# The distance-weighted product of the second layer, from full-precision passes to three split products

## The edit

AT and msg are held as high and low parts as well. ScalarE rounds AT's masked chunks to the high part (`AT_high`, the first one ahead of `hidden`, the others behind it) and makes msg's high part with its relu. GpSimd subtracts for AT's low part (`AT_low`), after the addition to xk and ahead of the next root. VectorE makes msg's low part in one operation ahead of the maskings. TensorE's product becomes `mm3` by chunk, each waiting for its low part. The new tiles lie over the first eight slots of adj, not five, so eight slots are reloaded; the raw weights move, and one load of ebc goes ahead of the reload.

```diff
+            ATp = pair("AT", [P, C, N])
+            msgp = pair("msg", [P, C, D])
-        WSLOTS = 5
+        WSLOTS = 8
...
-            return (b + RING - WSLOTS) % RING + WSLOTS
+            return (b + 2 * RING - WSLOTS) % RING + WSLOTS
...
             sp.wait_ge(s_gate, GATES * B)
+            sp.wait_ge(s_ebcC, 16)
+            load_ebc(1, 1, s_ebcC)
             with sp.Fori(0, WSLOTS) as i:
                 sp.dma_start(adj[:, i], adj_t[i].rearrange("(c p) i -> p c i", p=P)).then_inc(s_adj2, 16)
-            sp.wait_ge(s_ebcC, 16)
-            load_ebc(1, 1, s_ebcC)
...
-            def relu_msg(b):
-                pool.wait_ge(s_msgb, b + 1)
-                pool.tensor_tensor(gate[:], zero[:], zero[:], ALU.add)
-                pool.tensor_scalar(msg[:], msg[:], 0.0, None, ALU.max).then_inc(s_msgr, 1)
+            def AT_low(b):
+                for c in range(C):
+                    pool.wait_ge(s_ah, C * b + c + 1)
+                    pool.tensor_tensor(ATp[1][:, c, :], AT[:, c, :], ATp[0][:, c, :].bitcast(F32),
+                                       ALU.subtract).then_inc(s_al, 1)
...
-                relu_msg(t)
                 if not last:
                     make_xb(t + 1)
+                AT_low(t)
+                if not last:
                     root(1, t + 1, na)
                     x1_low(t + 1, 1 - p)
...
+            def AT_high(b, c):
+                act.wait_ge(s_A, C * b + c + 1)
+                act.copy(ATp[0][:, c, :], AT[:, c, :]).then_inc(s_ah, 1)
...
                     act.activation(AT[:, c, :], bank[DIST[c]][:], ACT.Exp).then_inc(s_exp, 1)
+                act.wait_ge(s_msgb, t + 1)
+                if not first:
+                    act.wait_ge(s_nmp, t)
+                act.activation(msgp[0][:], msg[:], ACT.Relu).then_inc(s_mh, 1)
+                AT_high(t, 0)
                 if not last:
                     hidden(t + 1)
+                for c in range(1, C):
+                    AT_high(t, c)
                 if not first:
                     x2_t(t - 1)
...
                 if not last:
                     make_h0(t + 1)
+                dve.wait_ge(s_mh, t + 1)
+                dve.scalar_tensor_tensor(out=msgp[1][:], in0=msg[:], scalar=0.0, in1=msgp[0][:].bitcast(F32),
+                                         op0=ALU.max, op1=ALU.subtract).then_inc(s_msgr, 1)
                 for c in range(C):
                     if c == 2 and not first:
                         finish_x2(t - 1)
...
-                pe.wait_ge(s_A, C * (t + 1))
                 pe.wait_ge(s_msgr, t + 1)
                 for c in range(C):
-                    ins = mm(bank[2][:], msg[:, c, :], AT[:, c, :], c == 0, c == C - 1)
+                    pe.wait_ge(s_al, C * t + c + 1)
+                    ins = mm3(bank[2][:], [m[:, c, :] for m in msgp], [a[:, c, :] for a in ATp], c == 0, c == C - 1)
                 ins.then_inc(s_nmp, 1)
```

More of the change, by code:

```diff
@@ L285, in build @@
         s_adj = sem("s_adj")
+        s_ah = sem("s_ah")
+        s_al = sem("s_al")
+        s_mh = sem("s_mh")
         s_adj2 = sem("s_adj2")
@@ L480, in raw @@
         def raw(at, n):
-            return adj[:, WSLOTS:WSLOTS + 3].rearrange("p s c n -> p (s c n)")[:, at:at + n]
+            first = at < 12 * D
+            slot = B - 3 if first else B - 2
+            at = at if first else at - 12 * D
+            return adj[:, slot:slot + 2].rearrange("p s c n -> p (s c n)")[:, at:at + n]
         SPLITS = ((w1p, 0), (conv2p, 12 * D), (conv1p, 2 * D), (whhp, 3 * D), (wihp, 6 * D))
```

## The program it belongs to

```python
h = relu(_bn(_conv1d(xc, conv1_w, 0), ...))      # 1 tap
h = _bn(_conv1d(h, conv2_w, 8), ...)             # 17 taps
x_conv = relu(h + xc)
s = x @ w_se.T + b_se
sq = sum(s * s, axis=-1)
A = exp(-(sq[:, :, None] + sq[:, None, :] - 2 * einsum('bnd,bmd->bnm', s, s))) * mask   # mask = adj
msg = relu(x @ w_msg.T + b_msg)
x_nmp = einsum('bnm,bmd->bnd', A, msg)           # <- the product that changes
gi = concat([x_conv, x_nmp]) @ w_ih.T + b_ih     # then a gated unit (GRU) with x
```

## The kernel as it stood

| | us |
|---|---|
| profiled execution | 857.27 |
| its span | 855.5 |
| TensorE (PE) busy | 816.4 (95%) |
| VectorE (DVE) busy | 681.6 (80%) |
| ScalarE (ACT) busy | 441.5 (52%) |
| GpSimd (POOL) busy | 365.2 (43%) |
| the stretch 60 to 530 us: PE / DVE / ACT / POOL busy | 465.9 / 375.1 / 176.0 / 164.0 |
| one subtraction for a low part on GpSimd, 128 x 512 | 1.374 each |
| the message product on TensorE, 128 records | 57.6 |

### Its profile

How to read it: one execution, slowest core, us unless ns; L and a number is a source line. 1 busy time by engine, 2 the same in 40 slices (tenths; PEclk the granted TensorE clock), 3 DMA queues, 4 the chain that set the end, 5 groups by cost and what they waited for, 6 DMA issues and landing times.

```text
span 855.5 us, 15290 instructions
## 1 busy us (share of the span) xinstructions
PE 816.4 (95%) x4577; PEld 620.0 (72%) x4577; DVE 681.6 (80%) x1756; ACT 441.5 (52%) x855; POOL 365.2 (43%) x419
## 2 busy tenths in 40 slices
PE   9899999999999999999999998868899999999995
PEld 7668768768778778778778676767867767676663
DVE  5958779779779779779679678699689999668896
ACT  1242442442343442432442443289799998278883
POOL 0523423413414314324324323100777777159996
PEclk9999999999999999999999999955999999999998
DMA  7021121121120120220230200080023334134422
GB/s 260 14 74 59 42 100 52 46 98 43 55 98 30 68 98 22 77 98 12 86 98 12 86 25 25 15 296 0 25 76 109 99 86 146 61 123 136 130 93 62
DMA packets 49216, 67.06 MB, mean 78 GB/s; under 512 B 3680, under 2 KB 21920, under 8 KB 49056
## 3 DMA queue, kind: packets, MB, share of 16 engines
q1 hardware_dynamic: 48752, 66.53, 24.0%
q10 hardware_dynamic: 432, 0.15, 0.1%
HBM read 49.86 MB, written 16.81 MB: 78 GB/s over the span
## 4 chain that ended last, share of the span: by engine, by line
PE 49%; issue 19%; DVE 14%; POOL 9%; ACT 8%; DMA 1%; POOLq 0%; DVEq 0%; SPq 0%
PE bank L1469 20%; PE wide L1469 5%; PE bank L1473 4%; PE bank L1475 4%; PE bank L1474 4%; PE bank L1690 3%; ACT zT L870 2%; ACT AT L870 2%; PE bank L1703 2%; POOL c_lo L657 2%; POOL msg L663 2%; PE bank L1479 2%; PE wide L1703 1%; POOL xk L641 1%; DVE AT L1131 1%
## 5 line engine op out<-in xcount | busy, mean ns | idle before, releaser
L1473 PE MATMUL bank<-c_hi,conv_hi 128*128 128x256 f32 x416 | 121.6, 292 | 1.6 <-POOL c_lo L657 1.6
L1475 PE MATMUL bank<-c_hi,conv_lo 128*128 128x256 f32 x416 | 117.2, 282 | 0.0
L1474 PE MATMUL bank<-c_lo,conv_hi 128*128 128x256 f32 x416 | 116.8, 281 | 0.0
L1473 PEld LDWEIGHTS bank<-c_hi,conv_hi 128*128 128x128 f32 x416 | 78.4, 189 | 11.6 <-issue 7.1
L1474 PEld LDWEIGHTS bank<-c_lo,conv_hi 128*128 128x128 f32 x416 | 78.4, 189 | 0.6
L1475 PEld LDWEIGHTS bank<-c_hi,conv_lo 128*128 128x128 f32 x416 | 78.3, 188 | 0.0
L806 ACT ACTIVATE AT<-bank 128x512 f32<-128x512 f32 x48 | 27.1, 609 | 92.7 <-PE bank L1469 92.7
L709 POOL TENSOR_SCALAR zT<-AT,c,d 128x512 f32<-128x512 f32 x64 | 56.4, 885 | 29.6 <-PE bank L1690 19.2
L87 POOL TENSOR_TENSOR na_y<-na_v,power 128x4 f32<-128x4 f32 x16 | 16.5, 1029 | 108.0 <-DVE na_v L81 108.0
L700 POOL TENSOR_TENSOR AT<-AT,hidT 128x512 f32<-128x512 f32 x32 | 40.7, 1272 | 49.3 <-ACT hidT L862 49.3
L1163 DVE SCALAR_TENSOR_TENSOR nT<-trT,ghT 128x512 f32<-128x512 f32 x16 | 11.1, 693 | 60.8 <-ACT trT L829 60.8
(11 more groups left out here) (303 smaller groups left out, 2311.0 us busy)
## 6 DMA issues: line engine op xcount, KB each, us to landing
adj<-adj_t SPq DMA_DIRECT2D x20, 1024.0 KB, 7.2
xk<-x_tok SPq DMA_DIRECT2D x16, 256.0 KB, 2.8
xT<-x_fm SPq DMA_DIRECT2D x16, 256.0 KB, 3.0
x_dram<-c1w SPq DMA_DIRECT2D x16, 256.0 KB, 2.0
wh_dram<-whk SPq DMA_DIRECT2D x16, 256.0 KB, 2.0
ebc<-ei_dram SPq DMA_DIRECT2D x16, 256.0 KB, 3.4
whk<-wh_dram SPq DMA_DIRECT2D x16, 256.0 KB, 2.6
hp_dram<-nT SPq DMA_DIRECT2D x16, 256.0 KB, 2.0
```

Source lines behind the costliest of these rows:

```text
L1473: pe.matmul(out_, w[0], x[0], start=start, stop=False)
L1474: pe.matmul(out_, w[0], x[1], start=False, stop=False)
L1475: return pe.matmul(out_, w[1], x[0], start=False, stop=stop)
```

## Expected

TensorE was taken as nearly always busy, VectorE's chain almost as long. With TensorE's gain eaten by a stall and VectorE 0.3 to 0.4 us later, 15 passes give about +4 us: 861.5 us, range 852 to 869.

## On the chip

New time over old: 1.0215, so slower.

The kernel with the change takes 877.28 us (median of 4 runs, 874.6 to 878.01) against 858.0 us before: the ratio is 1.0215, with a 95% interval of 1.0203 to 1.0228. It is slower by 19.3 us. The profiled execution took 878.01 us, with a span of 876.2 us.

What follows compares the result with a forecast made beforehand.

Steps and rivals of the forecast that it cites:

- The gain on TensorE: Product in each pass: 3.44 us becomes 2.8 us with twelve single-pass products, saving 0.65 us a pass, 10 us in all.
- VectorE's low part of msg: A new VectorE operation ahead of the masking of AT, adding about 0.69 us a pass.
- The first two maskings: VectorE's maskings, 2.39 us beside a GpSimd add, get back up to 1.1 us because that add comes earlier.
- GpSimd's four subtractions: 1.3 us each, lying over VectorE's last two maskings and the statistics, costing 0.4 to 1 us more there.
- The sum: Net growth of VectorE's chain: 0 to 0.6 us a pass, with VectorE 0.3 to 0.4 us later at yk's turn.
- The order of ScalarE's work: ScalarE rounds the first masked chunk before hidT, so TensorE stalls about 0.7 us at y_rows, eating the product's gain.
- The reload of eight slots: The reload ends long before it is needed.
- The strongest way to the other side: Masking early, stall short, 0.4 us a pass saved: 851 us; faster by over 0.2% had chance 0.24.

Runs made afterwards that it cites:

- TensorE's part alone: The change with only its twelve single-pass products, high parts standing in for low, rounded by masking and GpSimd's relu: 859.04 us, 1.0006 of the kernel before.

## Afterwards

### Why the prediction was wrong

The prediction forecast a slower kernel, 861.5 us within 852 to 869. The direction was right and the size was not: 877.28 us, a loss of 19.3 us where 4 were forecast. The step that failed is the sum of what the change adds to VectorE's work in a pass: 0.3 to 0.4 us were used, and it was 1.19 us.

The main cause is that each pass is bound by VectorE's unbroken run of operations, and the change made this run 1.19 us longer (from 9.84 to 11.03 us between the cast for h_hi and the last update of trT). The pass grew from 32.50 to 33.63 us, 16.9 us in 15 passes. Without either of two additions the loss shrinks, and without both it is gone: with VectorE's operation for msg's low part left out the kernel took 866.76 us, with GpSimd's four subtractions left out 864.38 us, and with both left out 856.86 us, where the kernel before had 858.64.

Point by point:

- **The gain on TensorE is real and off the path: right.** Twelve single-pass products take 2.84 us where the float32 ones took 3.44. With this part of the change alone the kernel took 859.04 us against 858.16, and TensorE's wait for yk, which VectorE finishes behind this run, grew from 0.47 to 1.17 us a pass.
- **VectorE's low part of msg, put at 0.69 us: right.** It adds 0.61 us, since the next operation starts before its end, and leaving it out shortened the pass by 0.65 us.
- **The first two maskings win back up to 1.1 us because GpSimd's addition to xk comes earlier: right on them, but a term was missing.** They fell from 2.31 to 1.20 us. The addition did not vanish: it now lies beside the cast for h_hi, which took 1.35 instead of 0.82 us, +0.52 us from start to start. TensorE, which waits for the low part made behind this cast, now idles 0.36 us a pass there (4.7 us in 13 waits), and did not before. With the addition put behind the first subtraction for AT's low part the cast took 0.43 us. The prediction counted what the move freed and not what it met.
- **GpSimd's four subtractions cost 0.4 to 1 us on the last two maskings: too low.** It was 1.17 us (1.20 to 2.37).
- **The sum, 0 to 0.6 us a pass on VectorE, used as 0.3 to 0.4: the step that failed.** The terms are +0.52, +0.61, -1.11 and +1.17, which give +1.19 us. Most of the gap is the cast, which the sum left out (0.52 us), and the rest the subtractions: a sum of 0.3 to 0.4 holds 0.7 to 0.8 us for them.
- **The order of ScalarE's work stalls TensorE by 0.7 us ahead of y_rows, which eats the product's gain: too high, and off the path.** The stall is 0.38 us, and TensorE still waits 1.3 us for yk later in the pass. The gain is lost to the wait for VectorE. The stall mattered only with GpSimd's subtractions left out, where VectorE waited 0.29 us for y_rows.
- **The reload of eight slots costs nothing: in accord with the runs.** With the reload kept and both low parts left out the kernel was at 0.9976 of the time before (0.9964 to 0.9987), and from the start of ScalarE's Sx in the last pass to the end it took 341.2 us against 341.7.
- **The last pass was not looked at.** There VectorE has no conv input (h0) of a next batch to make, comes to msg's low part at once, and waited 3.77 us for ScalarE's relu, which stands behind four exps. From this pass on the profiled execution took 3.2 us longer. TensorE's clock also fell in that pass for 6.8 us. The stretch from Sx to nT in it was 26.2 us before and 29.9 after. It was 28.3 us with TensorE's part alone, where the clock fell as long and this wait does not exist, and 26.1 without the low part of msg, with neither. So an estimate from these four executions gives about 2 us to the clock and 1.6 us to the wait.

The strongest way to the other side, 851 us with VectorE's gain whole and GpSimd's subtractions almost free, needed the opposite of what these subtractions do to the maskings (+1.17 us).

### What to carry to other kernels

Add up the run of the engine that others wait for, from start to start, with each new operation in it, before counting what a faster TensorE gives: here 0.6 us saved on TensorE, with nothing else changed for VectorE, became 0.7 us more of waiting. An operation moved to GpSimd is not free for VectorE; where 128 x 512 subtractions or additions met a cast, maskings or a small scalar operation of VectorE, they cost it 0.5 to 1.2 us a place, and moving the addition along only changed which operation paid. In the first and last pass, where neighbours are left out, look again at what each operation waits for.

### What the runs showed of the hardware

Where VectorE and GpSimd both worked on operands in SBUF, one mostly stood until the other was done. In a pass after the change, the last of the four maskings of AT with two of GpSimd's subtractions for AT's low part:

```profile
313.19 1.29 POOL L671 TENSOR_TENSOR AT_lo<-AT,AT_hi 128x512 fp32r<-128x512 f32 x1 [0.39 <-ACT AT_hi L795]
313.27 1.76 DVE L1155 TENSOR_TENSOR AT<-AT,adj 128x512 f32<-128x512 f32 x1
...
314.44 1.74 POOL L671 TENSOR_TENSOR AT_lo<-AT,AT_hi 128x512 fp32r<-128x512 f32 x1
314.95 0.74 DVE L1158 SCALAR_TENSOR_TENSOR trT<-bank,bnsc,x1T 128x512 f32<-128x512 f32 x1
```

The masking, 0.68 us when alone, starts 0.08 us after the first subtraction and ends at 315.03, 0.55 us after that one's end. The next subtraction, 1.29 us when alone, takes 1.74 and so stands for most of the masking's work. The update of trT, which has one of its inputs in PSUM, took 0.74 us beside the running subtraction, as it does alone. The Trainium skill, SBUF — State Buffer, section Who interferes with whom, says that VectorE and GpSimd share one pair of ports as an exclusive lock, that VectorE contends for it with two SBUF inputs, when GpSimd's instruction reads SBUF, or in the 2-port modes of copy, cast and tensor_scalar, and that the one that issues second fully blocks. By that rule, the trace agrees: the masking, the cast for h_hi (1.35 us beside GpSimd's addition to xk, 0.43 with it moved away) and even na_v on 128 x 4 elements (1.06 us at the end of a subtraction, 0.17 alone) stood, trT did not. In one place the trace shows less than a block to the end, and there the measurement stands: in the kernel before, the cast for h_hi took 0.82 us, from 298.30 to 299.12, while GpSimd's relu of msg ran from 298.24 to 299.73.

TensorE's clock also fell once in the last pass, which was not expected. The stretch from 534.3 to 541.8 us of the change, and the stretch in the same place of the kernel before:

```profile
534.30:541.80 7.50, 6.62 (x31) 6.25 (x32) 7.16 (x17) 0.79 (x3) 3.87 (x4) 0.54 0.01 2
```

```profile
516.80:524.30 7.50, 6.25 (x46) 5.79 (x47) 7.16 (x17) 0.99 (x4) 3.84 (x4) 1.00 0.01 2
```

The granted clock (third number from the end) is 0.54, nearly all of the stretch at the lower level of 1.2 GHz, against 1.00, and 31 products were begun instead of 46. In both kernels TensorE had just waited 2.12 us for ghT, so this wait alone does not decide it. The clock fell in the same pass in four of the other five kernels, behind the same wait: for 6.8 us with TensorE's part alone, as after the change, and for 3.4 us in three. It did not fall in the one without VectorE's low part of msg. What decides it is left open.
